# 3x3 queries computed in the 5x5 taps, 3x3 keys and values for two pixels at once, and an early load of the second image

### What is the reference?

```python
qkv = conv1x1(layer_norm(x))                       # 16 heads, each 8 q, 8 k, 8 v channels
s3 = conv1x1_per_head(depthwise3x3(qkv))           # 24 -> 24 channels in every head
s5 = conv1x1_per_head(depthwise5x5(qkv))
for s in (qkv, s3, s5):                            # all heads of all three scales
    q, k, v = relu(q_of(s)), relu(k_of(s)), concat(v_of(s), 1)
    out = (v k^T) q;  out = out[:-1] / (out[-1] + eps)
x = x + conv1x1(concat(out))
```

### Which lines change?

The 5x5 weights use 24 of a slot's 32 outputs. The new kernel puts a head's 3x3 queries into the 8 free ones (3x3 taps set into the middle of a 5x5 field of zeros). The 3x3 keys and values are 16 channels; two such sets, one shifted by a pixel, fill the 32 outputs, and the moving operand takes every second pixel, so that 512 columns cover the whole image. A group has three units: one of three steps, two of five. The 3x3 scale needs four transposes instead of eight in a head group, and one eviction of 512 elements instead of two of 256. The 3x3 queries are applied from the 5x5 unit's tile, so all 5x5 units must be evicted first. The host lays out weights, biases, floors and a mask `keep` for this, and the biases are summed in three operations. X of image 1 is issued right after X of image 0. The order of VectorE's work around the fewer units is redone.

```diff
+K_OUT, FREE_OCTET = (2, 2, 0, 0), (1, 0, 3, 2)
+UNITS = 3 * HG
+TR_FIRST, TR_UNITS = (0, 2 * HG, 3 * HG), 5 * HG
...
             def _(sp):
                 sp.dma_start(X[:, 0:N], d["x"][0]).then_inc(w_in, 16)
+                sp.dma_start(X[:, N:2 * N], d["x"][1]).then_inc(x_in, 16)
...
                 copies(0)
-                for b in range(1, B):
-                    sp.dma_start(X[:, b * N:(b + 1) * N], d["x"][b]).then_inc(x_in, 16)
+                for b in range(2, B):
+                    sp.dma_start(X[:, b * N:(b + 1) * N], d["x"][b]).then_inc(x_later, 16)
...
                 def conv(i, odd, u):
-                    hg, s, j = u // 4, 1 + u // 2 % 2, u % 2
+                    hg, s, j = u // 3, min(u % 3 + 1, 2), max(u % 3 - 1, 0)
                     conv_done.wait(dve, i, u + 1)
 
                     nd_done.wait(dve, i, 0 if s == 1 else 2)
-                    dve.tensor_scalar(att[:, slot_of(odd, s), hg, j * HALF:(j + 1) * HALF], cv[j][:, :], bias[:, s, hg:hg + 1],
-                                      floor[:, hg:hg + 1], ALU.add, ALU.max).then_inc(relu_ready.sem, 1)
+                    dve.tensor_scalar(att[:, slot_of(odd, s), hg, j * HALF:(j + 1) * HALF], cv[u % 2][:, :], bias[:, s, hg:hg + 1],
+                                      floor[:, s, hg:hg + 1], ALU.add, ALU.max).then_inc(relu_ready.sem, 1)
...
+                    for k in range(1 if s == 1 else 2):
+                        n = tr_at(s, hg, k)
+                        tr_done.wait(act, i, n + 1)
+                        if s == 1:
+                            to = tok[:, :, :, 0:P].rearrange("p t o (h g e) -> p t o h g e", g=HG, e=DIM)[:, :, :, :, FREE_OCTET[hg]]
+                            of = tr[n % 2][:, :].rearrange("p (t o h e) -> p t o h e", t=8, o=2, h=4)
...
                 def center_half(b, j, first):
                     if b == 1:
-                        pe.wait_ge(x_in, 16 * (B - 1))
+                        pe.wait_ge(x_in, 16)
+                    if b == 2:
+                        pe.wait_ge(x_later, 16 * (B - 2))
...
+                    for k in ((0,) if scales == (1,) else (1, 2) if scales == (2,) else (0, 1, 2)):
+                        u = 3 * hg + k
+                        n, j = (3, 0) if k == 0 else (5, k - 1)
...
+                            relu_ready.wait(pe, i, u - 1)
+                        n_rows, step = (H, 2) if k == 0 else (H // 2, 1)
+                        for dy in range(n):
+                            row = 16 * j + dy + (5 - n) // 2
+                            for h in range(4):
+
+                                src = rep[:, (HG * i + hg) % REPS, h, row * PITCH:(row + n_rows) * PITCH].rearrange("p (y x) -> p y x", x=PITCH)
+                                last = pe.matmul(cv[u % 2][SLOT * h:SLOT * (h + 1), :].rearrange("p (y x) -> p y x", y=n_rows), (tap5 if k else tap3)[:, 4 * hg + h, dy, :],
+                                                 src[:, :, 0:W:step], start=(dy == 0), stop=(dy == n - 1))
+                        last.then_inc(conv_done.sem, 1)
...
                 def apply(i, s, j, slot, last_turn):
+
                     n = 2 * s + j
+                    if s == 1:
+                        relu_ready.wait(pe, i, UNITS)
...
-                    apply(i, 1, 0, s1, last)
-                    apply(i, 1, 1, s1, last)
+                    apply(i, 1, 0, s2, last)
+                    apply(i, 1, 1, s2, last)
```

More of the change, by code:

```diff
@@ L340 @@
 ATTENTION_CONSTS = [("center", P), ("mean_of", P), ("wq", HG * P), ("projw", 3 * C), ("bias", 3 * HG), ("blocks", 4 * HG),
-                    ("eps", 2), ("floor", HG), ("projb", 1)]
+                    ("eps", 2), ("floor", 3 * HG), ("projb", 1), ("keep", 3 * HG)]
 def linear_attention(nc, sems, X, ident, d, scratch, weights, owner, big, w12, w3):
@@ L352, in linear_attention @@
             part[name], at = consts[:, at:at + n], at + n
-        center, mean_of, wq, floor, eps, projb, blocks = (
-            part[n] for n in ("center", "mean_of", "wq", "floor", "eps", "projb", "blocks"))
+        center, mean_of, wq, eps, projb, blocks = (
+            part[n] for n in ("center", "mean_of", "wq", "eps", "projb", "blocks"))
         bias = part["bias"].rearrange("p (s g) -> p s g", s=3)
+        floor, keep = (part[n].rearrange("p (s g) -> p s g", s=3) for n in ("floor", "keep"))
+        bias_ps = sb("bias_ps", [P, 3, HG])
         projw = part["projw"].rearrange("p (s c) -> p s c", s=3)
@@ L369, in linear_attention @@
         pw = att[0:NDX * HD3, 1, 0, :].rearrange("p (s h o) -> p s h o", s=2, h=HEADS)
-        dw = att[0:NDX * HD3, 1, 1, 0:2 * HEADS * NDX].rearrange("p (s h y) -> p s h y", s=2, h=HEADS)
+        dw = att[0:NDX * HD3, 1, 1, 0:26 * HEADS]
+        dw3 = dw[:, 0:6 * HEADS].rearrange("p (w h y) -> p w h y", w=2, h=HEADS)
+        dw5 = dw[:, 6 * HEADS:26 * HEADS].rearrange("p (o h y) -> p o h y", o=4, h=HEADS)
         tok = sb("tok", [P, 8, 2, P + 1])
@@ L388, in linear_attention @@
         cleared = sem("cleared")
-        x_in, w_in, zeroed, taps_made, bias_ps_done, bias_made = (
-            sem(n) for n in ("x_in", "w_in", "zeroed", "taps_made", "bias_ps_done", "bias_made"))
+        x_in, x_later, w_in, zeroed, taps_made, bias_ps_done, bias_made = (
+            sem(n) for n in ("x_in", "x_later", "w_in", "zeroed", "taps_made", "bias_ps_done", "bias_made"))
         xc_done, sq_ready, var_done, sd_ready = sig("xc_done", 2), sig("sq_ready", 2), sig("var_done", 2), sig("sd_ready", 2)
@@ L395, in linear_attention @@
         rep_in = [sig(f"rep_in{g}", REP_BYTES) for g in range(HG)]
-        relu0_ready, conv_done, relu_ready = sig("relu0_ready", HG), sig("conv_done", 16), sig("relu_ready", 16)
-        tr_done, tok_ready, gram_done, w2_ready = sig("tr_done", 24), sig("tok_ready", 24), sig("gram_done", 3), sig("w2_ready", 6)
+        relu0_ready, conv_done, relu_ready = sig("relu0_ready", HG), sig("conv_done", UNITS), sig("relu_ready", UNITS)
+        tr_done, tok_ready, gram_done, w2_ready = sig("tr_done", TR_UNITS), sig("tok_ready", TR_UNITS), sig("gram_done", 3), sig("w2_ready", 6)
         nd_done, den_ready, rden_ready, out_ready = sig("nd_done", 6), sig("den_ready", 6), sig("rden_ready", 6), sig("out_ready", 6)
@@ L414, in route_bank, with tr_at @@
             return (gram_ps, tr0, tr1)[g] if b == B - 1 else gram_ps
-        def conv_at(s, hg, j):
-            return hg * 4 + (s - 1) * 2 + j
+        def tr_at(s, hg, k):
+            return TR_FIRST[s] + (hg if s == 1 else 2 * hg + k)
         def slot_of(odd, s):
@@ L438, in copies @@
                         if group >= REPS:
-                            conv_done.wait(sp, (group - REPS) // HG, 4 * ((group - REPS) % HG + 1))
+                            conv_done.wait(sp, (group - REPS) // HG, 3 * ((group - REPS) % HG + 1))
                         for h in range(2 if group == 0 else 4):
@@ L445, in _ @@
                 copies(0)
-                for b in range(1, B):
-                    sp.dma_start(X[:, b * N:(b + 1) * N], d["x"][b]).then_inc(x_in, 16)
+                for b in range(2, B):
+                    sp.dma_start(X[:, b * N:(b + 1) * N], d["x"][b]).then_inc(x_later, 16)
                 for b in range(1, B):
                     copies(b)
-                conv_done.wait(sp, B - 1, 16)
+                conv_done.wait(sp, B - 1, UNITS)
                 for to, of in gated_loads(d, w12, w3):
@@ L482, in _ @@
                 dve.wait_ge(bias_ps_done, 2)
-                dve.tensor_tensor(bias[:, 1:3, :], gram_ps[:, 0:2 * HG].rearrange("p (s g) -> p s g", s=2), bias[:, 1:3, :], ALU.add).then_inc(bias_made, 1)
+                dve.tensor_tensor(bias_ps[:, :, :], gram_ps[:, 0:3 * HG].rearrange("p (s g) -> p s g", s=3), keep, ALU.mult).then_inc(bias_made, 1)
+                dve.wait_ge(bias_made, 1)
+                dve.tensor_tensor(bias[:, 1:3, :], bias_ps[:, 0:2, :], bias[:, 1:3, :], ALU.add).then_inc(bias_made, 1)
+                dve.wait_ge(bias_made, 2)
+                dve.tensor_tensor(bias[:, 2, :], bias_ps[:, 2, :], bias[:, 2, :], ALU.add).then_inc(bias_made, 1)
                 router.prepare(dve, gram_ps, bias_ps_done)
@@ L552, in _ @@
                 K = NDX * HD3
[L553 to L556, removed]
+                for w in range(2):
+                    octet = slice(2 * DIM * w, 2 * DIM * (w + 1))
+                    dve.tensor_tensor(tap3[:, :, :, octet], pw[:, 0, :, None, octet].broadcast_to([K, HEADS, 3, 2 * DIM]),
+                                      dw3[:, w, :, :, None].broadcast_to([K, HEADS, 3, 2 * DIM]), ALU.mult).then_inc(taps_made, 1)
+                for o in range(4):
+                    octet = slice(DIM * o, DIM * (o + 1))
+                    dve.tensor_tensor(tap5[:, :, :, octet], pw[:, 1, :, None, octet].broadcast_to([K, HEADS, 5, DIM]),
+                                      dw5[:, o, :, :, None].broadcast_to([K, HEADS, 5, DIM]), ALU.mult).then_inc(taps_made, 1)
                 relu0(0, 0, True)
@@ L573, in turn @@
```

(126 more changed lines are left out.)

6 lines of the change are left out of this document (2 added, 4 removed).

### What does the profiler show before the change?

The page is one execution under the profiler, slowest core; times in us unless marked ns, Lnnn a source line. Parts: engine busy times, 40 slices in busy tenths (PEclk is TensorE's granted clock), DMA queues, the critical chain, the costliest instruction groups (busy, mean ns, idle before and its releaser), DMA issues. The chain is left out here.

```text
span 2096.8 us, 45622 instructions
## 1 busy us (share of the span) xinstructions
PE 1668.7 (80%) x16932; PEld 908.6 (43%) x16933; DVE 1073.2 (51%) x2168; ACT 730.4 (35%) x1705; POOL 451.1 (22%) x459
## 2 busy tenths in 40 slices
PE   4699999999999999971999993674789995169943
PEld 2134343434343434331566662541655554147731
DVE  3227565565646555643344335613989846511128
ACT  2022222313132313111333334431778757423323
POOL 1000202011111102022355552300000003725432
PEclk8899999999999999995999995796899996589975
DMA  8716262626253444441222225305011100123213
GB/s 281 193 31 173 61 159 62 164 57 157 68 126 93 114 107 107 115 141 32 62 71 75 71 58 160 99 2 104 4 44 24 43 23 30 36 78 93 68 54 135
DMA packets 116366, 187.45 MB, mean 89 GB/s; under 512 B 21881, under 2 KB 87437, under 8 KB 113123
## 3 DMA queue, kind: packets, MB, share of 16 engines
q1 hardware_dynamic: 98680, 138.94, 26.2%
q0 software_dynamic: 15696, 43.50, 6.3%
q10 hardware_dynamic: 1818, 2.58, 0.4%
HBM read 74.74 MB, written 55.93 MB: 62 GB/s over the span
## 5 line engine op out<-in xcount | busy, mean ns | idle before, releaser
L785 PE MATMUL attention_ps_a<-moe_big,attention_tap 120*32 120x512 f32 x4096 | 450.3, 595 | 5.1 <-DMA moe_big<-attention_pad 5.1
L785 PEld LDWEIGHTS attention_ps_a<-moe_big,attention_tap 120*32 120x32 f32 x4096 | 139.8, 109 | 305.3 <-issue 296.5
L331 POOL DMA_INDIRECT rows<-attention_r_xt,attention_r_slot x128 | 124.7, 974 | 441.8 <-DVE attention_r_slot L288 266.8
L514 DVE TENSOR_SCALAR attention_att<-attention_ps_a,attention_consts 128x512 f32<-128x512 f32 x128 | 103.5, 809 | 206.3 <-PE attention_ps_a L785 203.3
L537 DVE RECIPROCAL attention_rs<-attention_sq 128x512 f32<-128x512 f32 x48 | 160.7, 3348 | 42.6 <-ACT attention_sq L685 41.8
L1471 POOL DMA_INDIRECT results<-gated_y,gated_dest x144 | 139.9, 971 | 154.0 <-ACT gated_y L1412 100.4
L2049 PE MATMUL sample_ps_s<-sample_spread,sample_dist 64*32 64x64 f32 (+1 forms) x6144 | 123.3, 250 | 40.3 <-DVE sample_spread L1956 22.1
L2000 ACT ACTIVATE sample_spread<-sample_dist,sample_own 128x1024 f32<-128x1024 f32 x128 | 140.3, 1154 | 41.7 <-DVE sample_dist L1944 41.6
L1349 PE MATMUL gated_ps_x<-moe_big,gated_xT 128*128 x296 | 142.4, 605 | 9.2 <-issue 5.7
L2049 PEld LDWEIGHTS sample_ps_s<-sample_spread,sample_dist 64*32 64x32 f32 (+1 forms) x6144 | 107.3, 111 | 87.6 <-issue 87.0
L1440 DVE TENSOR_TENSOR gated_hid<-gated_gate,gated_ps_x 128x256 f32<-128x256 f32 x148 | 59.2, 419 | 153.4 <-ACT gated_gate L1407 147.5
(11 more groups left out here) (259 smaller groups left out, 2605.2 us busy)
## 6 DMA issues: line engine op xcount, KB each, us to landing
moe_big<-attention_pad SPq DMA_DIRECT2D x630, 114.8 KB
rows<-in_zeros POOLq DMA_DIRECT2D x12, 1225.5 KB, 11.8
gated_xin<-rows SPq DMA_DIRECT2D x38, 258.0 KB, 2.9
k_yin<-results SPq DMA_DIRECT2D x16, 512.0 KB, 4.7
sample_image<-xrows SPq DMA_DIRECT2D x32, 256.0 KB, 4.6
moe_big<-in_moe_w SPq DMA_DIRECT2D x3, 2048.0 KB
limited_xin_e<-rows SPq DMA_DIRECT2D x9, 645.0 KB, 4.6
X<-in_x SPq DMA_DIRECT2D x8, 512.0 KB, 6.6
```

The costliest lines, as they stand in the source:

```text
L331: pool.indirect_dma_start(self.rows, bass.IndirectOffsetOnAxis(ap=self.slot[:, b % 2, j, t:t + 1], axis=0), self.xt[:, (b + (j if b == B - ...
L514: dve.tensor_scalar(att[:, slot_of(odd, s), hg, j * HALF:(j + 1) * HALF], cv[j][:, :], bias[:, s, hg:hg + 1], floor[:, hg:hg + 1], ALU.add ...
L785: last = pe.matmul(rows16(cv[j][SLOT * h:SLOT * (h + 1), :]), taps[s - 1][:, 4 * hg + h, dy, :], src[:, :, 0:W], start=(dy == 0), stop=(dy ...
```

### How fast was the old version?

| | |
|---|---|
| time, median of 3 runs | 2097.68 us (2097.49 to 2098.36) |
| the profiled execution | 2098.69 us, span 2096.8 us |
| TensorE matmul busy | 1668.7 us (80%) |
| VectorE busy | 1073.2 us (51%) |
| ScalarE busy | 730.4 us (35%) |
| 172 to 284 us | PE 106.64 of 112 us, DVE 66.45, ACT 29.76, clock 1.00 |
| 284 to 396 us | PE 107.01 of 112 us, DVE 66.59, ACT 29.00, clock 1.00 |
| 60 to 172 us | PE 89.57 of 112 us, DVE 40.50, ACT 18.20, clock 0.91 |
| 930 to 960 us | PE 11.04 of 30 us, clock 0.68 |

### What did the forecast say?

The prediction took TensorE to set the pace in attention; savings of 84 + 16 + 18 = 118 us, less 4 us for new waits, took 2097.7 us to 1984 us, range 1966 to 2006 us.

### What happened to the run time?

New time over old: 0.9476, so faster.

The changed kernel takes 1988.0 us (median of four runs, 1986.61 to 1989.31) against 2097.89 us for the kernel before: ratio 0.9476, 95% interval 0.946 to 0.9492. That is 109.9 us less; 1984 us was forecast. The profiled execution took 1988.08 us with a span of 1986.2 us.

A forecast was written before the change was run, and what follows sets the result against it.

The forecast's parts named there:

- 12 dropped steps an image: Attention convolutions on TensorE: twelve of 64 steps go at 0.877 us each, 10.5 us an image, 84 us for eight.
- a slow strided read: Rival in the 3x3 steps: every-second-element reads take three times 0.877 us, about 2150 us; twice, 2068 us; called a small chance.
- The 3x3 scale's token phase: Before the Gram product: four evictions of 512 elements replace eight, some 2 us less an image, 16 us for eight.
- The end of the wait for the second image's X: TensorE's 19.6 us wait and some 2 us of slow matmuls go, 4 us may be given back: net 18 us.
- new waits: Attention: 4 us taken off, as the fifth unit's eviction, the choice of experts and 3-step units stand closer together.

### Why was the prediction right, with one term too large?

The kernel got 109.9 us faster, ratio 0.9476, mainly because TensorE, which does not wait inside an image's convolutions, has 96 fewer steps of them (a step is one vertical tap, four matmuls of 512 columns side by side; an image has 52 instead of 64). Two smaller causes are a wait for a load that is gone and a shorter token phase. The main one is shown: with three steps added to each 3x3 unit again, and all else left new, the kernel took 2075.2 us instead of 1988.0 us. An image's convolution stretch is 9.15 us shorter, 73 us for eight.

- The forecast took 12 dropped steps an image at 0.877 us each, 84 us. The mechanism was right and the term mis-sized by 11 us. The step that failed is the assumption that the 3x3 steps that stay cost the same as before while they read every second pixel. They take 0.96 us instead of 0.86 us: twelve of them take back 1.2 us an image, about 9.5 us in all. With the same units reading neighbouring elements, an image took 97.73 us instead of 98.92 us; with the stride kept and rows twice as long, it took 98.76 us. So it is the stride and not the shorter rows. The whole kernel without the stride took 1982.8 us, only 5.2 us less, in runs that spread over 7 us; the size of the cost rests on the records and not on that time. The forecast had named a slow strided read only as a threefold or twofold price that would have undone most of the gain; the real one is 1.12-fold. The remaining 2 us are the price of a step, 0.877 us by busy time with lead-ins, 0.86 us by the spacing of the weight loads.
- On that read, the Trainium skill ("SBUF — State Buffer", section "Door 1: The DMA port swizzle", in the note on cachelines) says that two accesses to the same 16-byte line reach full bandwidth, and that fp32 may be strided up to four elements for free. A stride of two fp32 elements puts two into each line, so by that rule the step would have stayed at 0.86 us. The trace does not agree: 0.96 us with the stride, 0.86 us without. The measurement decides.
- The 3x3 scale's token phase was forecast to save 2 us an image, 16 us. It saved 1.94 us, 15.5 us. The phase from the first transpose to the Gram product took 5.46 us before and takes 3.51 us now, where 3.2 us were forecast. The new eviction of 512 elements takes 0.63 us, or 1.14 us for two in a row, rather than the 0.69 us assumed from another one, but TensorE now waits 0.52 us for it in the middle. With the old number of transposes and evictions restored, the kernel took 2003.8 us, 15.8 us more.
- The end of the wait for the second image's X was forecast to give 18 us net. The stretch from the first image's qkv to the second's got 31.65 us shorter. It has no 3x3 token phase in it, so 9.15 us of that are the shorter convolutions; the other 22.5 us are the wait of 19.6 us, 1.9 us of slow matmuls right behind it, and 1 us of smaller pieces, 0.8 us of it a shorter wait for the copies ahead of the first convolution. The first qkv starts 1.98 us later. Net 20.5 us, so this term was 2.5 us too small. With the load put back behind the copies, and all seven images' X waited for at once, the kernel took 2011.37 us, 23.4 us more, and its first qkv started 0.6 us earlier. The rest of the 1.98 us was not separated; larger loads ahead of it and the biases' additional operations are likely. The 23.4 us are above 20.5 us as the centering then starts at 105.80 us, about where it was, and the shorter convolutions ahead of it only lengthen the wait for X, to 21.7 us.
- 4 us were taken off for new waits. They did not come: the convolution stretch shortened by 9.15 us, and 64 steps of 0.86 us less 40 of 0.86 and 12 of 0.96 us are 9.1 us. From the 3x3 Gram product to the next image's convolutions it takes 29.04 us in both kernels.

Convolutions 73.2, tokens 15.5 and X 20.5 us are 109.2 us of the 109.9; the remaining 0.7 us is less than the runs of one kernel differ by. The forecast had 11 us too many in the first term and 0.5 us in the second, 2.5 us too few in the third, and 4 us taken off in vain. The last two offset more than half of the first, so that the sum came within 4 us is in part luck.

### What carries over to other kernels?

Where one engine has no idle time in a stage, count its steps and price what stays as well as what goes: here a read of every second fp32 element raised a matmul step by 12% and took back a ninth of what the dropped steps save. Filling idle output columns with another product cost nothing in these units: the matmul had 120x32 weights before too, and the 5x5 steps kept their 0.86 us with all 32 outputs in use. Issuing a load earlier can be worth more than the wait it ends, here 23.4 us against a wait of 19.6 us before, because work ahead of the wait that gets shorter saves nothing until the load lands in time.

### What did the runs show of the hardware that was not expected?

- An fp32 matmul of 120x32 weights and 512 columns, four side by side, is spaced at 0.86 us for neighbouring elements, in 16 rows of 32 or 32 rows of 16, and at 0.96 us for every second element, at a granted clock of 1.00.
- ScalarE's eviction from PSUM to strided tokens took 402 ns for 256 elements and 626 ns for 512, so doubling the elements added 0.22 us. Two in a row overlap: 0.78 us for two of 256, 1.14 us for two of 512.
- After the wait of 19.6 us for X the centering's four records took 3.78 us at a granted clock of 0.50, the lower of the two levels (1.2 GHz), and again 3.78 us, at 0.52, after the wait of 21.7 us with the load put back. Where the wait was gone they took 1.88 us at a granted clock of 1.00 (2.4 GHz). TensorE had been idle right before in the first two cases, and in the convolutions in the third.
